# A four-stage graph network on eight cores: the softmax products shared between two engines, and every engine's order of work replaced

**Trace summary.** How to read it: one execution, slowest core, us unless ns; L and a number is a source line. 1 busy time by engine, 2 the same in 40 slices (tenths; PEclk the granted TensorE clock), 3 DMA queues, 4 the chain that set the end, 5 groups by cost and what they waited for, 6 DMA issues and landing times.

```text
span 314.3 us, 7379 instructions; the slowest of 8 cores (312.5 to 314.3 us)
## 1 busy us (share of the span) xinstructions
PE 300.1 (95%) x2424; PEld 271.1 (86%) x2424; DVE 251.3 (80%) x1001; ACT 194.4 (62%) x630; POOL 71.9 (23%) x98
## 2 busy tenths in 40 slices
PE   7998899999999999999999999999999999999986
PEld 2888799899989879888999799988998979989875
DVE  2698899999998996698288869896857898549893
ACT  1556775679556996566365468786446684238561
POOL 2017430321510131134013202122440222120001
PEclk9799999999999999999999999999999999999999
DMA  5957501011100000010000000000100000000002
GB/s 142 307 67 174 200 19 50 3 50 35 34 3 17 2 2 3 2 50 2 18 2 24 27 2 3 0 2 1 36 33 2 0 4 33 2 35 1 2 0 70
DMA packets 14895, 11.49 MB, mean 37 GB/s; under 512 B 2949, under 2 KB 13962, under 8 KB 14858
## 3 DMA queue, kind: packets, MB, share of 16 engines
q1 hardware_dynamic: 14858, 11.03, 12.6%
HBM read 8.93 MB, written 2.10 MB: 35 GB/s over the span
## 4 chain that ended last, share of the span: by engine, by line
PE 53%; DVE 33%; issue 5%; DMA 4%; ACT 4%; SPq 0%; DVEq 0%; ACTq 0%
PE ps L1561 48%; DVE area_a L1153 5%; DVE ps L1142 4%; PE ps L1864 3%; DVE stats L942 3%; DVE hn L955 3%; DVE row_max L1142 2%; DMA area_a<-l_wqkv 2%; DVE h_lo L966 2%; DMA x<-l_wv_t 2%; PE ps L1575 1%; ACT area_a L663 1%; DVE y_lo L1106 1%; DVE area_b L1160 1%; DVE mv L947 1%
## 5 line engine op out<-in xcount | busy, mean ns | idle before, releaser
L663 ACT ACTIVATE area_a<-ps,row_max 128x128 f32<-128x128 f32 x128 | 45.7, 396 | 13.5 <-DVE row_max L1142 13.2
L365 POOL TENSOR_TENSOR rstd<-veps,expo 128x2 f32<-128x2 f32 x32 | 24.0, 751 | 87.9 <-DVE veps L950 87.4
L1142 DVE CUSTOM_DVE_ANT_0 ps<-penalty,ps 128x128 f32<-128x128 f32 x128 | 32.8, 324 | 4.2 <-PE ps L1561 4.1
L663 ACT ACTIVATION_READ_ACCUMULATOR area_a<-ps,row_max 128x1 f32 x128 | 30.1, 235 | 0.0
L1153 DVE TENSOR_SCALAR area_a<-area_a,inv_exps 128x128 f32<-128x128 f32 x128 | 28.7, 290 | 0.5
L1561 PE MATMUL ps<-k_lo,h_hi 128*128 128x256 f32 (+1 forms) x96 | 27.4, 295 | 1.7 <-ACT h_hi L512 1.7
L942 DVE BATCH_NORM_STATS2 stats<-x 128x6 f32<-128x256 f32 x64 | 23.9, 415 | 5.6 <-DMA x<-x 5.4
L1561 PE MATMUL ps<-k_hi,h_hi 128*128 128x256 f32 (+1 forms) x96 | 26.7, 288 | 0.0
L1160 DVE TENSOR_TENSOR area_b<-ps,bias_T 128x512 f32<-128x512 f32 x32 | 21.4, 685 | 4.4 <-PE ps L1864 4.3
L1561 PE MATMUL ps<-k_hi,h_lo 128*128 128x256 f32 (+1 forms) x96 | 24.3, 302 | 0.3 <-DVE h_lo L966 0.3
L955 DVE TENSOR_SCALAR hn<-x,mv,rstd 128x256 f32<-128x256 f32 x48 | 19.4, 448 | 3.9 <-POOL rstd L365 3.8
(11 more groups left out here) (167 smaller groups left out, 943.0 us busy)
## 6 DMA issues: line engine op xcount, KB each, us to landing
x<-x SPq DMA_DIRECT2D x8, 256.0 KB, 3.5
out_x<-x SPq DMA_DIRECT2D x8, 256.0 KB, 2.2
area_a<-l_wqkv SPq DMA_DIRECT2D x3, 512.0 KB, 6.5
adj_ij<-adj SPq DMA_DIRECT2D x8, 128.0 KB, 3.5
adj_ji<-adj_t SPq DMA_DIRECT2D x8, 128.0 KB, 2.2
area_b<-l_wk SPq DMA_DIRECT2D x3, 256.0 KB, 7.3
area_c<-l_w SPq DMA_DIRECT2D x2, 256.0 KB, 6.2
area_c<-l_wout SPq DMA_DIRECT2D x1, 512.0 KB, 7.3
```

What stands on the lines that cost most here:

```text
L365: gp.tensor_tensor(rstd[k][n % 2][:, :], veps[k][n % 2][:, :], expo[:, :], ALU.pow).then_inc(sem[f"rstd{k}"], 1)
L663: e = act.activation(half(exps, q)[:, i, :], bank(f"dots{q}", n)[:, i * N:(i + 1) * N], ACT.Exp, bias=half(row_max, q)[:, i:i + 1], scale= ...
L1142: last = dve.tensor_tensor_reduce(out=scores, in0=penalty[n % 2][:, q // 2, :], in1=scores, scale=1.0, scalar=CAP, op0=ALU.add, op1=ALU.mi ...
```

**Old kernel.**

| | before |
|---|---|
| time, median of 3 | 318.16 us |
| time of the profiled execution | 316.12 us |
| span of its slowest core | 314.3 us (cores 312.5 to 314.3) |
| TensorE (PE) busy | 300.1 us, 95% |
| VectorE (DVE) busy | 251.3 us, 80% |
| ScalarE (ACT) busy | 194.4 us, 62% |
| GpSimd (POOL) busy | 71.9 us, 23% |
| chain that ended last | PE 53%, DVE 33%, issue 5%, DMA 4%, ACT 4% |

**Computes.**

```python
# layer 0: three hops over a transition matrix
alpha = A * exp(leaky_relu(sj[:, None, :] + si[:, :, None] + ab))
T = alpha / (sum(alpha, -1) + 1e-12)
H = relu(X @ Wk[0] + (T @ X) @ Wk[1] + (T @ T @ X) @ Wk[2] + bk.sum(0))
# layer 1: softmax attention over edges, elu        # layer 2: three graph convolutions
# layer 3: eight heads of 64
dots = where(m2, einsum('bhid,bhjd->bhij', q, k) * scale, -big)
attn = softmax(dots, axis=-1) * LA
attn = attn + LG * adj + LD * exp(-dist)
out = einsum('bhij,bhjd->bhid', attn, v)            # then @ W_out + b_out
```

**Modification.** Quarters 0 and 2 of each pair have their softmax product on GpSimd (`probs`), quarters 1 and 3 on VectorE, there in one instruction of 128x512 in place of four of 128x128. The warm-up of TensorE has 7 matmuls in place of 12 (and a second pair of them later). The order of the steps of all five queues, the loads among them, the PSUM bank of every tile, and the releases that a TensorE step waits for are replaced. The steps themselves stay as they were. The diff, cut: the rest are reordered lines of the same kind.

```diff
-    WARM_UP = 12
+    WARM_UP = 7
...
@@ sync: loads
-            load_x(1)
             load_columns()
             load_wv_t()
+            load_x(1)
+            load_bias_rows()
             load_weight("k2")
+            load_w1_t()
             load_weight("k1")
+            load_weight("k0")
             load_x(2)
-            load_weight("k0")
-            load_w1_t()
+            load_adj(1)
+            load_weight("g1")
             load_x(3)
-            load_bias_rows()
-            load_adj(1)
-            load_weight("g3")
-            load_weight("w1")
             load_adj(2)
-            load_weight("g1")
             load_weight("g2")
             load_adj_t(1)
             load_masks()
+            load_weight("w1")
+            load_adj_t(2)
+            load_weight("wv")
...
@@ gpsimd: the end of its list
+            probs(0, 7)
+            probs(2, 7)
+            probs(0, 8)
+            probs(2, 8)
             x3_bias(8)
...
@@ vector
             def s_probs(q, n):
                 dve.wait_ge(*upto(f"inv_exps{q}", n))
-                for i in range(HALF):
-                    last = dve.tensor_scalar(half(exps, q)[:, i, :], half(exps, q)[:, i, :], half(inv_exps, q)[:, i:i + 1], None, ALU.mult)
-                last.then_inc(sem[f"attn{q}"], 1)
+                dve.tensor_tensor(half(exps, q), half(exps, q), half(inv_exps, q).unsqueeze(2).broadcast_to([P, HALF, N]), ALU.mult)\
+                    .then_inc(sem[f"attn{q}"], 1)
...
@@ vector: the end of its list
             s_rsum(1, 8)
-            s_max(3, 8)
             s_probs(1, 8)
-            s_max(2, 8)
-            s_rsum(0, 8)
-            s_probs(0, 8)
             s_rsum(3, 8)
-            s_x4(1, 7)
             s_probs(3, 8)
             s_rsum(2, 8)
-            s_probs(2, 8)
             s_at(0, 8)
             s_at(1, 8)
+            s_at(3, 8)
             s_at(2, 8)
-            s_at(3, 8)
+            s_x4(1, 7)
             s_x4(0, 7)
...
@@ tensor: the start of its list
             attention_constant()
             attention0()
+            biases()
+            keep_clock(2)
             f_transpose0(1)
+            attention1()
+            f_hop2_hi(1, att0=1, c0=1)
+            f_hop2_lo(1)
             keep_clock(2)
-            f_hop2_hi(1)
-            f_hop2_lo(1)
-            f_hop1(1)
-            f_logits0(1)
-            attention1()
-            f_hop0(1, c0=1)
-            biases(att0=1, h0_lo=1)
-            f_trans_T(1, sup2=1)
...
```

More of the change, by code:

```diff
@@ L149, in build @@
         BANK = {
-            "attc": (0,),
[7 rows of a table removed]
-            "bias": ((1, 2),),
-            "TRANS_T": (3, 6, 3, 2, 1, 7, 6, 7),
[3 rows of a table removed]
[L163 to L169, removed]
[16 rows of a table removed]
-            "warm": (7,),
+            "attc": (7,),
+            "att0": (6,),
+            "bias": ((0, 2),),
[6 rows of a table added]
+            "TRANS_T": (1, 6, 4, 7, 2, 6, 2, 3),
[3 rows of a table added]
+            "H_PRIME": (6, 3, 4, 7, 2, 4, 2, 2),
+            "ZT": (5, 4, 6, 4, 1, 6, 2, 3),
+            "Y1": (1, 3, 7, 7, 3, 6, 7, 4),
+            "SUP_A": (5, 1, 2, 6, 7, 5, 7, 4),
+            "Y2": (6, 6, 3, 6, 3, 1, 4, 5),
+            "SUP_B": (5, 4, 1, 5, 3, 0, 0, 7),
+            "OUT": (3, 4, 3, 2, 5, 6, 6, 6),
[16 rows of a table added]
+            "warm": (3,),
         }
@@ L421, in _ @@
             masks(1)
+            bias(1)
             power(1, 1)
             masks(2)
-            bias(1)
+            distance(2)
             power(0, 4)
-            distance(2)
-            bias(2)
-            distance(3)
             power(1, 2)
@@ L434, in _ @@
             power(0, 6)
+            power(2, 2)
+            bias(2)
             x2_bias(2)
-            power(2, 2)
             power(1, 4)
+            power(1, 5)
             power(0, 7)
-            power(1, 5)
+            power(2, 3)
+            power(0, 8)
             x3_bias(1)
-            power(0, 8)
             power(3, 1)
+            power(1, 6)
             x2_bias(3)
-            power(2, 3)
-            power(1, 6)
             power(3, 2)
+            power(2, 4)
+            distance(3)
+            x2_bias(4)
+            probs(0, 1)
             masks(3)
-            x2_bias(4)
-            power(2, 4)
+            probs(2, 1)
             power(2, 5)
+            x3_bias(2)
+            probs(0, 2)
+            x2_bias(5)
+            probs(2, 2)
+            masks(4)
+            power(2, 6)
             bias(3)
             distance(4)
[L453 to L456, removed]
+            power(1, 7)
             power(3, 3)
[L458 to L461, removed]
             x3_bias(3)
@@ L464, in _ @@
             power(3, 4)
+            power(1, 8)
+            bias(4)
+            probs(0, 3)
             power(2, 7)
+            probs(2, 3)
+            probs(0, 4)
+            distance(5)
+            probs(2, 4)
             masks(5)
[L467 to L471, removed]
             x3_bias(4)
@@ L474, in _ @@
             power(3, 5)
+            x3_bias(5)
+            bias(5)
+            power(3, 6)
+            distance(6)
             power(2, 8)
-            x3_bias(5)
-            x2_bias(8)
[L478 to L485, removed]
+            masks(6)
+            probs(0, 5)
+            masks(7)
+            bias(6)
+            probs(2, 5)
+            distance(7)
+            probs(0, 6)
+            probs(2, 6)
+            bias(7)
+            x3_bias(6)
+            masks(8)
+            power(3, 7)
+            distance(8)
+            x2_bias(8)
             x3_bias(7)
             power(3, 8)
+            bias(8)
+            probs(0, 7)
+            probs(2, 7)
+            probs(0, 8)
+            probs(2, 8)
             x3_bias(8)
@@ L753, in _ @@
             f_elu(3)
+            f_agg1(6)
+            s_sup_a(2)
+            f_exp_adj(3)
+            f_wh(4)
+            f_h1(5)
             relu_hi(2, 2)
             relu(2, 2)
[L756 to L759, removed]
             f_logits1(4)
-            f_h0(7)
-            f_apply2(3)
+            f_apply2(3)
+            s_sup_b(2)
+            f_zt(3)
+            f_exp1(4)
+            s_h3(1)
+            relu_hi(1, 3)
+            relu(1, 3)
@@ new lines, in _ @@
+            f_neg(4)
+            f_wh(5)
+            f_elu(4)
+            s_sup_a(3)
+            s_q(1)
+            f_h0(7)
+            f_h1(6)
+            s_k_01(1)
+            f_logits1(5)
+            f_apply2(4)
+            f_exp1(5)
+            f_zt(4)
+            s_exps(1, 1)
+            s_exps(0, 1)
+            s_h3(2)
+            s_v(1)
+            relu_hi(1, 4)
+            f_neg(5)
+            s_exps(2, 1)
+            f_elu(5)
+            relu(1, 4)
+            s_exps(3, 1)
@@ L799, in _ @@
[L799 to L812, removed]
+            f_exp1(6)
+            s_exps(1, 2)
+            f_apply2(5)
+            s_ot(1, 1)
+            s_exps(0, 2)
+            s_sup_a(4)
+            f_neg(6)
@@ L813, in _ @@
+            f_trans_T(7)
+            f_elu(6)
+            f_agg1(7)
             relu_hi(2, 4)
             relu(2, 4)
+            s_exps(3, 2)
+            f_zt(5)
+            s_exps(2, 2)
             s_v(2)
-            f_exp_adj(5)
-            f_zt(5)
+            f_h0(8)
             s_ot(0, 2)
             s_sup_b(4)
+            f_exp_adj(4)
+            f_sup2(8)
+            f_row_logit(8)
+            f_exp0(8)
             s_ot(1, 2)
+            f_apply2(6)
+            f_h1(7)
@@ L821, in _ @@
             relu_hi(1, 5)
             relu(1, 5)
-            f_wh(6)
+            f_zt(6)
+            f_wh(7)
+            f_trans_T(8)
+            s_h3(3)
             s_sup_a(5)
-            f_logits1(6)
-            f_trans_T(8)
-            f_exp1(6)
+            f_logits1(7)
+            f_exp1(7)
+            relu_hi(1, 6)
+            f_agg1(8)
+            s_q(3)
             relu_hi(2, 5)
             relu(2, 5)
[L830 to L833, removed]
+            f_neg(7)
@@ L852, in _ @@
             s_exps(1, 3)
-            s_k_01(4)
             s_exps(3, 3)
             s_exps(2, 3)
-            f_h1(8)
+            s_k_01(4)
             s_q(4)
             s_sup_a(6)
+            s_ot(0, 3)
+            f_apply2(7)
+            s_exps(0, 4)
+            s_exps(1, 4)
+            s_exps(3, 4)
+            s_exps(2, 4)
+            relu_hi(2, 6)
+            s_v(4)
+            s_ot(1, 3)
+            f_h1(8)
+            relu(2, 6)
+            f_zt(7)
+            s_sup_b(6)
@@ L1221, in _ @@
-            f_apply0(5)
-            f_x2(1)
+            low_part("g3", D)
+            f_pos(1)
+            f_transition(4)
+            f_x2(1)
+            f_apply0(5)
+            low_part("wq", INNER)
+            f_h1_lo(2)
+            f_hops(3)
+            f_h0_lo(5)
             f_wh_logits(2)
+            f_x1(3)
             f_stats2(1)
-            f_hops(3)
+            f_stats1(3)
```

(334 more changed lines are left out.)

894 lines of the change are left out of this document (297 added, 597 removed), and 51 rows, old and new, of the table BANK.

**Estimate beforehand.** The prediction took TensorE to bound the kernel. Gains of 1.0 (middle), 1.0 (24 to 40 us), 0.8 (end) and zero (start) sum to 2.8 us, less 0.8 for new waits: 318.16 - 2.0 = 316.2 us, range 312.8 to 320.0.

**Effect.** Run time went down by 2.8%.

The new kernel takes 309.13 us (median of 4 runs, 307.81 to 309.79), the kernel before beside it 317.98 us. The ratio is 0.9716, with a 95% interval of 0.9683 to 0.9749: faster by 2.8%, about 9 us, where 2 were forecast. The profiled execution took 309.79 us, the span of its slowest core is 308.0 us (the others 303.3 to 306.5). In two executions of this case (345.79 us of the kernel before, 346.92 us of a variant of the new one) the four cores of one die had a lower granted clock, 0.81 to 0.85; they are left out of the ratios.

A forecast was written before the change was run, and what follows sets the result against it.

The forecast's parts named there:

- the worth of the products: Middle of the kernel: TensorE waited 2.8 us in all for the softmax products, of which 1.0 us would be gained.
- new waits of a strict list: Whole kernel: 0.8 us taken off the 2.8 us sum for new waits of a list as strict as the old one.
- The bound: Whole kernel: TensorE, busy 300.1 of 314.3 us, keeps its work, so at most its 14.2 idle us can be gained.
- The start: Start: first weights come about 1 us later, but attention and bias matmuls fill the gap; gain zero.
- From 24 to 40 us: TensorE idles 2.47 us there while late weights load; the new load order puts these later, gain 1.0 us.
- At the end: End: two products less on VectorE, 1.5 us, against 0.55 us more latency of the last one; gain about 0.8 us.
- The rival way: GpSimd's one order: products behind waiting steps hold transposes and TensorE, 16 quarters at 0.3 us, about 321 us; slower 0.28.
- GpSimd's product: On GpSimd: about 1.28 us for a quarter; 16 add 20 us, and each moved quarter comes 0.55 us later.

**Why the prediction was wrong.**

The forecast was 316.2 us, a gain of 2.0 us; measured were 309.13 us beside 317.98, a gain of about 9. The direction was right, the size was not.

**The main cause.** Half of the softmax products left VectorE's queue, in an order of work that can use the room; neither half of the change does it alone. With the new order alone (all products on VectorE, four instructions each) the time ratio was 0.9994, with the products alone in the old order 0.9924, with both 0.9716. In the new order the move to GpSimd was worth 2.0% with one instruction for a product (all on VectorE: 0.9911) and 2.4% with four (0.9994 to 0.9754). The gain lies behind about 110 us, where layer 3 begins: TensorE's gaps from 110 to 290 us are 3.4 us before, 3.5 with the new order alone and 0.2 with both. The chain at the end of the new kernel is nearly unbroken work of TensorE,

```profile
290.98 5.01 PE ps L1560 x36
...
300.72 4.16 PE ps L1560 x40
```

while the order alone still ended with VectorE's products in the chain:

```profile
288.71 0.73 DVE area_a L1153 x4
```

**The step that failed** is the worth of the products. TensorE was seen to wait 2.8 us for them, of which the prediction gave back 1.0, and it priced the change of order apart from that. The table of waits names only the last releaser of a gap. A product also delays what stands behind it in VectorE's list: with all products put back on VectorE in the new order, the longest wait of TensorE, 2.1 us, was put down to layer 0's residual sum, which frees a PSUM bank. Ahead of that sum, in one run of VectorE without a gap, stood two products that the new kernel has on GpSimd, one of 0.8 us and one stretched to 1.90 us beside a GpSimd instruction; without them the same stretch of VectorE's list is 2.6 us shorter. And the room is worth what the order makes of it: 2.4 us for moving and merging the products in the old order, 0.9994 - 0.9716 = 2.8%, about 9 us, in the new one. The 0.8 us taken off for new waits of a strict list went the wrong way.

**The bound.** The prediction held that at most TensorE's 14.2 idle microseconds were to be had. The gain stayed below that, but idle time is no bound. In the profiled executions the span fell by 6.3 us: 3.5 us of idle time (14.2 to 10.7) and 2.8 us of busy time (300.1 to 297.3), five warm-up matmuls fewer among them. Matmuls can stand further apart than they need to and leave no gap. If each matmul is weighed by the time that its kind takes from one start to the next, an estimate from the traces, the old kernel was busy 1.105 us for 1 us of such work from 110 to 290 us, the new one 1.080, and the new order with all products on VectorE 1.086. From 110 to 290 us that is some 4 us; most of it came with the order, and the gaps went with the products. In the first 60 us TensorE's idle time rose by 1.8 us, behind them it fell by 5.3.

**The start** was put at zero and cost time. With 7 warm-up matmuls TensorE finished them at 4.5 us and stood until the first weights, 0.95 us on one core and 2.1 on another; then came matmuls of 2 columns, or of 1 to 3 rows, ahead of the large ones. The large matmuls, of 258 or 256 columns, went at half pace until 15.8 to 20.8 us on all eight cores. In the old kernel they did so on four cores, until 12.1 to 14.1 us, and on the other four hardly at all. Two such starts of the new kernel's core 2, and two of the old kernel's core 5 (start, duration):

```profile
12.85 0.42 PE L1560 MATMUL ps<-k_hi,h_hi 128*128 128x258 f32 x1
13.06 0.42 PE L1560 MATMUL ps<-k_lo,h_hi 128*128 128x258 f32 x1
```

```profile
9.32 0.28 PE L1561 MATMUL ps<-k_hi,h_hi 128*128 128x258 f32 x1
9.44 0.28 PE L1561 MATMUL ps<-k_lo,h_hi 128*128 128x258 f32 x1
```

0.21 us from one to the next is the lower of the two clock levels, 1.2 GHz, and 0.12 us the upper, 2.4 GHz. By the same estimate the new kernel's slowest core was near 3 us behind at 110 us; by the medians over the eight cores it is 1.5 us. With 12 warm-ups in it the ratio was 0.9684, not clear of 0.9716, so what the warm-up count is worth is open, and the order of the first steps was not tried by itself. The Trainium skill (TensorE: Matmul & The Clock Gate, What's actually happening) says that the low clock is the default and activity releases it. The traces agree in their first microseconds: in both kernels the warm-up matmuls of 512 columns start 0.43 us apart, half pace, from 1.3 to about 4 us. What brought the clock down again in the new kernel no run shows: on its core 2 it fell at about 8.3 us, with TensorE counted busy 7.34 of the 8 us from 8 to 16.

**The other terms.** From 24 to 40 us the new load order was to save 1.0 us; the idle time fell by 0.7 (2.47 to 1.76), and from 40 to 60 us it rose by 1.6 (0.28 to 1.87). At the end, two products less on VectorE were to gain 0.8 us; TensorE's idle time there fell by 0.9 (4.1 from 295 us on, 3.2 from 290 us on in the new kernel), as was said. The prediction read 3.8 us of idle time in the last stretch, but 0.7 of them lie behind the end of the span. The rival way, GpSimd's strict order holding transposes, did not come about: the new kernel has no wait of TensorE for a GpSimd product, though with the products put into the old list there were 0.9 us of them. Its price was also summed wrongly: 16 times 0.3 us with none of the gains is 318.16 + 4.8 = 323.0 us, not 321, and outside the stated range. GpSimd's product was put at 1.28 us and took 1.04 (median).

**What stays open** is which part of the new order uses the room. Orders, banks and releases hang together, and no part of them was tried alone. An idle VectorE instruction of 0.66 us for each moved product gave back 1.1% of the 2.8%, but it also stretched GpSimd's products from 1.04 to 1.40 us, so VectorE's time and the products' lateness are not separated. How much of the 2.0% is VectorE's time as such, and how much is that a product on VectorE can be stretched by GpSimd, is open too: on the slowest core such stretches of products add up to 2.3 us with the new order and all products on VectorE in four instructions each, and to none in the new kernel.

**What to carry to other kernels.**

Don't price an instruction that leaves a busy in-order queue by the waits that name it: count what stands behind it in the queue too, and look at the stretch where that queue feeds the bounding engine. An order and a placement that were made together must be judged together; either one alone gave 0.1% and 0.8%, both together 2.8%. Don't take an engine's idle time for all that can be gained on it: here some 4 us of the gain behind 110 us came out of time counted busy, by an estimate from the traces. And look at the start apart from the rest: a gain of some 9 us behind 110 us hid a loss of 1.5 to 3 us before it.

**What the runs showed of the hardware.**

VectorE and GpSimd can hold each other up, in either form of the product. In the new order with all products on VectorE, four 128x128 products took 1.90 us beside a GpSimd sum that had begun 0.04 us before, the first of them 1.31 us, where four took 0.73 us in the old kernel:

```profile
141.69 1.90 DVE L1153 TENSOR_SCALAR area_a<-area_a,inv_exps 128x128 f32<-128x128 f32 x4
```

```profile
141.65 1.27 POOL L397 TENSOR_TENSOR x_biased<-x,bias_rows 128x512 f32<-128x512 f32 x1 [0.87 <-DVE x L1115]
```

With one instruction for each product it fared no better, 1.78 us where it takes 0.69 alone. The same GpSimd sum had begun 0.04 us before it, at 140.72, and took 1.27 us:

```profile
140.76 1.78 DVE L1152 TENSOR_TENSOR area_a<-area_a,inv_exps 128x512 f32<-128x512 f32 x1
```

It also works the other way. With an idle VectorE instruction put behind each reciprocal, VectorE began first and kept its 0.66 us, and GpSimd's product took 1.40 us in place of 1.04:

```profile
117.91 0.66 DVE L1174 TENSOR_TENSOR idle<-idle 128x512 f32<-128x512 f32 x1
```

```profile
118.07 1.40 POOL L408 TENSOR_TENSOR area_a<-area_a,inv_exps 128x512 f32<-128x512 f32 x1 [11.59 <-DVE inv_exps L1165]
```

In each pair the one that began first kept its usual time. The Trainium skill (SBUF — State Buffer, Who interferes with whom) says that the two engines contend for a shared port pair alone, and that this is an exclusive lock. The traces agree: of the 1.78 us, 1.23 had gone when GpSimd's instruction ended, and 0.55 of VectorE's own 0.69 were left. So a product moved to GpSimd frees VectorE only if it doesn't run beside VectorE's own instructions of that kind; for the products in the new kernel it did not: the longest of the 16 on VectorE took 0.765 us, the median 0.691.

The granted clock has to be read with the pace. On the new kernel's slowest core the column says 1.00 from 8 to 16 us, while its matmuls of 258 columns, from 15.65 us on, started 0.21 us apart; on core 2 of the same execution it says 0.52 at the same pace.
